# Second attention: GpSimd subtracts the row maximum in place of VectorE, ahead of spreading the next keys

### What does this kernel compute?

```
scores = einsum('bhid,bhjd->bhij', q, k)
scores = scores + einsum('bhid,ijhd->bhij', q, pos_k)
scores = scores + einsum('ijhd,bhjd->bhij', pos_q, k)
attn   = softmax(scores / sqrt(D * 3.0), axis=-1)      # D = 16, 12 heads
out    = einsum('bhij,bhjd->bhid', attn, v) ... @ Wo + bo
h      = h + out
h      = h + L1_ffn(h)                                 # gate, best of 4 experts
```

### What does the change do?

GpSimd takes over the subtraction of the second attention. Its order in a pass was: spread the keys of pair i+3, power of pair i. It becomes: power of pair i, subtraction of pair i+2, spread of pair i+3. VectorE keeps the maximum.

```diff
-            def centre(at, biased_sem, biased_at):
+            def centre(at, biased_sem, biased_at, subtract=True):
                 dve.wait_ge(biased_sem, biased_at)
                 V.tensor_reduce(row_max, all_scores, AX, ALU.max).then_inc(sem["row_max"], 1)
+                if not subtract:
+                    return
                 dve.wait_ge(sem["row_max"], at + 1)
                 V.tensor_tensor(all_scores, all_scores, row_max..., ALU.subtract).then_inc(sem["centred"], 1)
...
-                centre(NP + i, sem["biased2"], i + 1)
+                centre(NP + i, sem["biased2"], i + 1, subtract=False)
...
+            def centre(i):
+
+                pool.wait_ge(sem["row_max"], NP + i + 1)
+                scores = sc_a[:].rearrange("p (g j) -> p g j", j=NTOK)
+                G.tensor_tensor(scores, scores, col[0:TT, 0, 32:32 + 2 * H].unsqueeze(2).broadcast_to([TT, 2 * H, NTOK]),
+                                ALU.subtract).then_inc(sem["centred"], 1)
+
             pool.wait_ge(sem["l1_k_stored"], NP)
             pool.wait_ge(sem["masks_ready"], 3)
-            for i in range(4):
-                spread_k1(i)
+            spread_k1(0)
+            for i in range(2):
+                spread_k1(i + 1)
+                centre(i)
             power(4, 0)
+            centre(2)
+            spread_k1(3)
             with pool.Fori(1, NP - 3) as i:
+                power(4, i)
+                centre(i + 2)
                 spread_k1(i + 3)
-                power(4, i)
-            for i in range(NP - 3, NP):
+            power(4, NP - 3)
+            centre(NP - 1)
+            for i in range(NP - 2, NP):
                 power(4, i)
```

### Where does the old version spend its time?

How to read it: one execution, slowest core, us unless ns; L and a number is a source line. 1 busy time by engine, 2 the same in 40 slices (tenths; PEclk the granted TensorE clock), 3 DMA queues, 4 the chain that set the end, 5 groups by cost and what they waited for, 6 DMA issues and landing times.

```text
span 727.7 us, 20609 instructions
## 1 busy us (share of the span) xinstructions
PE 608.0 (84%) x7912; PEld 549.3 (75%) x7913; DVE 419.1 (58%) x940; ACT 249.4 (34%) x675; POOL 256.0 (35%) x464
## 2 busy tenths in 40 slices
PE   2679899999999999997777876969898517999994
PEld 2569788888888888876666766868888407999994
DVE  2355867776778677757233465647888373433341
ACT  1133544545346445443222403414445201121110
POOL 2111534615435346155131002304322105666752
PEclk9778999999999999999756967959999657999998
DMA  8101011011010110000000162831322101122110
GB/s 304 56 20 37 8 41 39 10 36 46 9 36 13 42 36 9 0 11 11 1 10 10 43 189 62 329 103 57 96 87 66 37 0 30 48 59 59 59 34 14
DMA packets 22505, 39.28 MB, mean 54 GB/s; under 512 B 3360, under 2 KB 18219, under 8 KB 22078
## 3 DMA queue, kind: packets, MB, share of 16 engines
q1 hardware_dynamic: 19006, 29.57, 12.9%
q0 software_dynamic: 3168, 5.48, 2.6%
q10 hardware_dynamic: 288, 3.63, 1.3%
HBM read 27.93 MB, written 11.74 MB: 55 GB/s over the span
## 4 chain that ended last, share of the span: by engine, by line
PE 35%; DVE 21%; issue 16%; POOL 8%; ACT 5%; DVEq 4%; DMA 3%; POOLq 1%; SPq 0%; ACTq 0%
PE ps L813 6%; PE ps L482 4%; PE ps L827 4%; PE ps L393 4%; PE ps L434 3%; PE ps L409 3%; DVEq L1309 2%; DVE col L896 2%; DMA xg<-rel_scratch 2%; DVE xn_b L876 2%; PE ps L454 2%; DVE big L1138 2%; DVE hres L883 2%; PE ps L705 2%; PE ps L562 2%
## 5 line engine op out<-in xcount | busy, mean ns | idle before, releaser
L813 PE MATMUL ps<-kT_all,big 96*128 96x128 f32 (+1 forms) x528 | 65.7, 282 | 1.7 <-DVE big L1292 1.7
L813 PEld LDWEIGHTS ps<-kT_all,big 96*128 96x128 f32 (+1 forms) x528 | 63.0, 197 | 4.0 <-DVE big L1292 4.0
L434 PE MATMUL ps<-tokc,xg 128*108 128x192 f32 x264 | 50.3, 343 | 16.4 <-DVE xg L944 16.4
L1748 POOL TENSOR_TENSOR kblk<-kT_all,head_mask 128x864 f32<-128x864 f32 x11 | 17.9, 1627 | 126.9 <-PE ps L482 119.5
L482 PE MATMUL ps<-kblk,qz 64*108 64x144 f32 x792 | 58.5, 303 | 2.6 <-DVE sc_a L1154 1.4
L1591 ACT ACTIVATE big<-ps 128x384 f32<-128x384 f32 x44 | 21.6, 490 | 111.2 <-PE ps L813 111.2
L434 PEld LDWEIGHTS ps<-tokc,xg 128*108 128x108 f32 x264 | 44.3, 181 | 18.6 <-issue 13.6
L1610 POOL TENSOR_SCALAR col<-col 108x2 f32<-108x2 f32 x44 | 11.7, 265 | 130.1 <-DVE col L869 130.1
L409 PE MATMUL ps<-xnT_b,wc 96*128 96x216 f32 (+1 forms) x220 | 53.5, 386 | 4.5 <-ACT xnT_b L1339 4.5
L466 PE MATMUL ps<-wc,xnT_a 96*36 96x96 f32 (+1 forms) x1056 | 53.3, 261 | 4.4 <-DMA xnT_a<-rel_scratch 4.4
L482 PEld LDWEIGHTS ps<-kblk,qz 64*108 64x108 f32 x792 | 53.1, 182 | 5.0 <-DVE sc_a L1154 1.7
(11 more groups left out here) (207 smaller groups left out, 1339.0 us busy)
## 6 DMA issues: line engine op xcount, KB each, us to landing
x_sb<-x_in SPq DMA_DIRECT2D x22, 324.0 KB, 2.8
big<-moe_in SPq DMA_DIRECT2D x1, 5376.0 KB, 19.0
xg<-rel_scratch SPq DMA_DIRECT2D x22, 182.2 KB
wc<-w_in ACTq DMA_DIRECT2D x1, 2834.0 KB, 9.7
rel_scratch<-big SPq DMA_DIRECT2D x6, 445.5 KB
rel_scratch<-xnT_b SPq DMA_DIRECT2D x11, 162.0 KB, 2.0
xnT_a<-rel_scratch SPq DMA_DIRECT2D x11, 162.0 KB, 2.9
h_rows<-hres SPq DMA_DIRECT2D x11, 162.0 KB
```

The costliest lines, as they stand in the source:

```text
L434: nc.tensor.matmul(bk(u)[0:TT, 0:C], xg[:, u, k * TT:(k + 1) * TT], wt[:, k, :], start=(k == 0), stop=(k == KF - 1))
L813: last = nc.tensor.matmul(bank(u, m // 3)[:, m % 3 * TM:(m % 3 + 1) * TM], w1_now[0:HC + c, u, c, m * 128:(m + 1) * 128], mxT[0:HC + c, u, ...
```

### What were the times without the change?

| | |
|---|---|
| median of 3 runs | 730.92 us (728.94 to 735.1) |
| profiled execution, its own time | 729.53 us |
| its span in the trace | 727.7 us |
| busy PE / VectorE / ScalarE / GpSimd | 608.0 / 419.1 / 249.4 / 256.0 us |
| chain that ended last, by engine | PE 35%, DVE 21%, issue 16%, POOL 8%, ACT 5% |

### Did it help?

Change in run time: +0.9%.

| | before | after |
|---|---|---|
| median of 17 runs | 732.29 us (728.94 to 737.29) | 737.47 us (732.89 to 742.38) |
| ratio | | 1.009, interval 1.0065 to 1.0114 |
| profiled execution, its own time | (above) | 738.19 us |
| its span | (above) | 736.2 us |
| busy PE / VectorE / ScalarE / GpSimd | (above) | 612.1 / 419.6 / 249.4 / 273.6 us |

The ratio stands for 6.6 us (4.8 to 8.3), the two medians differ by 5.2. GpSimd is busy 17.6 us longer. VectorE, rid of eleven subtractions of 1.06 us, is nevertheless not busy for less: 419.1 before, 419.6 after. That is the first thing to explain.

A forecast was written before the change was run, and what follows sets the result against it. It took a ring of dependences in the second attention, not a full engine, as the bound. 10 x 0.66 = 6.6 us, with a little for contention 7.3, gave 738.2 us, range 734.0 to 742.5.

The forecast's parts named there:

- Per pass: Second attention, maximum to exponential: subtraction on GpSimd lengthens each pass on the ring by about 0.66 us.
- the operation's part: Subtraction of 864 columns: 1.63 us on GpSimd against VectorE's 1.07, so 0.56 us more per pass.
- the handoffs': Two extra handoffs between engines around the subtraction, estimated at 0.1 us together per pass.
- What doesn't matter: Next keys' spread, done near 511.3, still hides behind the gate's matmul; VectorE's saved time buys nothing.
- The count: Of the second attention's 11 passes some 10 are on the ring, the first partly waiting for transfers: 6.6 us.
- The small addition for contention: VectorE's normalisation beside GpSimd: a little for contention, taking the added time from 6.6 to 7.3 us.
- The total: Whole kernel: 738.2 us, range 734.0 to 742.5; chances 0.04 faster by over 1%, 0.43 within 1%, 0.53 slower.
- one ring, the one through VectorE: Second attention: waits through VectorE, ScalarE and the gate's matmul go round once per pair of tiles in 10.48 us.

### Why the prediction came out right, with one step wrong

**Main cause.** Each steady pass of the second attention is a ring of dependences, in which the end of one pass lets the next begin, and the subtraction is a link of it: VectorE did it in 1.06 us, GpSimd needs 1.64 alone and 1.71 beside VectorE's normalisation. The pass grew from 10.48 to 11.16 us. With the subtraction put back on VectorE and GpSimd's new order kept, the pass was 10.5 us and the time that of before (733.22 against 733.42 us); with the spread behind the subtraction cut from 2.6 to 0.2 us the pass stayed at 11.16. So it is the operation itself, not the order and not the spread. The Trainium skill, GPSIMD Engine Reference, section 4.1 Engine selection, puts two-input elementwise work at about twice VectorE's time on GpSimd; this case's traces show 1.64 us against 1.06, 1.55 times, and the measured factor is the one that counts here.

**Per pass: right.** The prediction gave 0.66 us per pass, 0.56 for the operation and 0.1 for handoffs. Measured 0.68. The link from maximum to exponential grew by that much, from 1.12 to 1.80 us: 0.65 for the operation, which was 1.71 and not 1.63 us long, and 0.03 for the handoffs. So two small errors nearly cancel: the operation's part was put 0.09 us too low, the handoffs' 0.07 too high.

**What doesn't matter: right.** It held that the spread of the keys, though later, still hides behind the gate's matmul, and that VectorE's freed time buys nothing. Both were so: the spread ends 1.1 us before that matmul does, and VectorE's freed time is not even there, as it is busy 419.6 us in place of 419.1.

**The count: wrong.** It took 10 of 11 passes to be on the ring, because only the first was thought to wait for transfers. The traces have five gaps between passes at full price and the last pass, six in all; the first five gaps together are 63.46 us before and 63.35 after. In both kernels the third and the fourth pass wait for a transfer there, about 1 and over 7 us. So the ring accounts for 4.0 us, not 6.6. That the waits are what hides the rest is argued, and they don't hide everything: with the subtraction done twice the first five gaps grew to 69.02 us, and with it cut to a third and the spread cut to 8 columns they fell to 59.41.

**The small addition for contention: not shown in that place.** It was put at 0.7 us in all, for VectorE and GpSimd beside each other. What they do to each other was large, but mostly off the path: the normalisation grew from 0.67 to 2.07 us, as its second half waited until GpSimd's subtraction was done; its transposes were finished 1.3 us before ScalarE came to copy them. On the path it was the 0.07 us of the subtraction. With the two engines held apart the subtraction took 1.64 and the normalisation 0.67 us, so the link was 0.07 us shorter; the passes of that kernel were 11.27 us and longer, since the later spread made the scores wait. The Trainium skill, SBUF — State Buffer, section Who interferes with whom, has VectorE and GpSimd share a pair of ports that one of them holds for a whole instruction, and names `tensor_scalar` among VectorE's operations that can take it; 1.78 us in place of 0.37 agrees.

**The total: near, partly by luck.** Forecast 738.2 us, measured 737.47. The forecast added 7.3 us to 730.92, the median of three runs, where 17 runs of the kernel before gave 732.29; and the ring explains 4.0 us of the 7.3. The measured difference, 5.2 us between the medians or 6.6 (4.8 to 8.3) by the ratio, is more than the ring shows. The rest, about 1 to 4 us, isn't settled. A candidate is TensorE's clock: in the kernel with the spread cut away, one steady pass took 11.88 us at a granted clock of 0.86, beside 11.16 at 1.00, and with the subtraction doubled two passes lost 1.9 us each at 0.79 and 0.78. In the change's own profiled execution all steady passes were granted 1.00, so for the change this is argued, not shown. The clock of whole executions points the same way: its mean was 0.888 over the 17 runs of the change and 0.891 over 26 later runs of the kernel before, and in both kernels the executions with the lower clock were the longer ones, by about 4 us per 0.01. At equal clock the change is longer by 4.6 us (3.6 to 5.6; an estimate, from straight lines through these 43 runs), near the ring's 4.0. What made the clock lower isn't shown.

**What the prediction didn't see.** It saw one ring, the one through VectorE. With the subtraction cut to a third and the spread cut to 8 columns the pass was 10.48 us again, on a second ring that runs only through TensorE and ScalarE. So in a steady pass the longer link cost its full 0.68 us, and a link shorter than VectorE's gained nothing.

### What carries over to other kernels?

Before an operation is moved to a slower engine, look whether its end releases the next link of a repeating chain; if so the difference in duration is paid in every pass that the chain bounds, and those passes have to be counted one by one, not taken as all. That the slower engine is idle for 63% of the time doesn't help a chain. And an operation moved to GpSimd also changes who runs beside whom: a VectorE operation that used to run alone may now wait for GpSimd's, as half of the normalisation did here (1.78 us in place of 0.37).

### What did the runs show that was not expected?

- Half of the normalisation on VectorE, 0.37 us alone, took 1.78 us beside GpSimd's 1.71 us subtraction. With the subtraction cut to a third both halves took 3.46 us in place of 0.67 and ended only behind three operations of GpSimd that followed each other without a gap. Why the normalisation got in after one operation in the first case and not in the second isn't known.
- VectorE's division, which reads two tiles of SBUF, and GpSimd's spread were both longer where they met, in the kernel that held subtraction and normalisation apart: 1.27 us in place of 1.06, and 1.72 in place of 0.90.
- The granted clock of a stretch is a mean of two levels, 2.4 and 1.2 GHz; after the change one matmul of the scores took between 0.28 and 0.57 us. Steady passes in which the clock fell cost 0.7 (0.86, 11.88 against 11.16) to 2.3 us (0.76, 14.02 against 11.69) more. In the profiled executions it fell there only in kernels whose passes were longer than 10.5 us, but not in every such kernel: after the change TensorE was busy for 9.6 of each 11.16 us, against 9.55 of 10.48 before, and kept 1.00.
